# X in four quarters, regrouped loads and a new order of work in an eight-core token and attention kernel

### What is the reference?

```python
patches = xp[:, :, idx, :]                       # 16 time steps, stride 8
xf = jnp.fft.rfft(patches, axis=-2, norm='ortho')
h = concatenate([xf.real, xf.imag]) @ W.T        # tokens
h = jnp.concatenate([h, txt], axis=1)
h = h + attn(_layernorm(h))                      # q, k, v; k2/k2s, kv = k2^T v, v + q2 kv
# ffn(_layernorm(h)): causal attention of 4 heads, then 8 experts
probs = softmax(flat @ router_w.T); tp, ti = top_k(probs, 2)
out = out + weights[:, e:e+1] * ((silu(flat @ w1[e].T) * (flat @ w3[e].T)) @ w2[e].T)
```

### What was edited?

- X is loaded in four quarters of 16 variates, each with its own semaphore, taps, copy, transpose and copy into H. A tap product has 128 columns instead of 256, and there are twice as many.
- The identity matrix leaves the table of constants, and the matrices used first leave the small weights: each has its own load. Behind X now come identity, first weights, text, later weights, remaining constants, expert weights. The rows of the small weights that no stage reads are not loaded.
- `WARM` is 11 instead of 8. Bank 0 (G's) counts as freed at place 0 rather than before it, so the other banks are given out ahead of it.
- `ORDER` is new. It holds 115 dummies in 22 places instead of 196 in 40. None stands before `tap.0`.

```diff
-XCH = 2
+XCH = 4
-WARM = 8
+WARM = 11
+FREED0 = 0
...
 ORDER = """
-    keep.0.12 tap.0 a_stats.0 prep_qk.0 tap2.0 tok_copy.0 tap.1 keep.1.4 tok_turn.0 tap2.1 tok_place.0 keep.2.4 wvo.0 tok_turn.1 a_turn.0 prep_mask.0 a_rstd.0
-    keep.3.8 tok_copy.1 keep.4.12 a_qk.0 keep.5.8 bb.0 a_kr.0 a_norm.0 a_turn.1 wvo_copy.0 cen.0 tok_place.1 prep_id.0 keep.6.4 a_qk.1 keep.7.4 a_bias.0
...
+    prep_qk.0 tap.0 tap2.0 tap.1 tap2.1 tap.2 tap2.2 tok_turn.0 a_kr.0 tok_turn.1 tok_copy.0 tok_copy.1 wvo.0 tap.3 tap2.3 tok_turn.2 tok_turn.3 a_turn.0
+    a_stats.0 tok_copy.2 wvo_copy.0 tok_place.0 tok_place.1 a_rstd.0 bb.0 a_norm.0 tok_copy.3 prep_ln1.0 tok_place.2 tok_place.3 keep.0.6 a_kr.1 a_xT.0 keep.1.4
+    prep_id.0 keep.2.1 a_rstd.1 a_qk.0 a_stats.1 a_rstd.2 a_stats.2 cen.0 a_turn.1 keep.3.1 a_square.0 a_norm.1 a_norm.2 keep.4.6 a_turn.2 a_r.0 a_n2.0
...
-    banks, user, freed = {}, dict.fromkeys(range(8)), dict.fromkeys(range(8), -1)
+    banks, user, freed = {}, dict.fromkeys(range(8)), {0: FREED0, **dict.fromkeys(range(1, 8), -1)}
...
             sp.dma_start(X[:, 0], x[0]).then_inc(z["s_x0"], 16)
             sp.dma_start(X[:, 1], x[1]).then_inc(z["s_x1"], 16)
-            sp.dma_start(cst[:, :], consts).then_inc(z["s_cst"], 16)
-            sp.dma_start(small[:, :], w_small).then_inc(z["s_small"], 16)
+            sp.dma_start(X[:, 2], x[2]).then_inc(z["s_x2"], 16)
+            sp.dma_start(X[:, 3], x[3]).then_inc(z["s_x3"], 16)
+            sp.dma_start(cst[:, K_ID:K_ROT], eye).then_inc(z["s_id"], 16)
+            sp.dma_start(small[0:C + 1, S_QK:S_FFN], w_early).then_inc(z["s_small"], 16)
             sp.dma_start(H[:, TILES - 1, :], txt).then_inc(z["s_txt"], 16)
+            sp.dma_start(small[0:C, S_FFN:S_COLS], w_late).then_inc(z["s_late"], 16)
+            sp.dma_start(cst[:, K_ROT:K_COLS], consts).then_inc(z["s_cst"], 16)
...
             def tok_place(b):
                 ac.wait_ge(z["h_tp"], b + 1)
-                ac.activation(H[:, 4 * b:4 * b + 4, :].rearrange("p (h t) c -> p h t c", h=2),
-                              bank[banks["tok_turn", b][0]][:, 0:4 * C].rearrange("p (t h c) -> p h t c", t=2, h=2), ACT.Copy).then_inc(z["h_copied"], 1)
+                ac.activation(H[:, 2 * b:2 * b + 2, :].rearrange("p h c -> p (h c)"), bank[banks["tok_turn", b][0]][:, 0:2 * C], ACT.Copy).then_inc(z["h_copied"], 1)
...
             def a_stats(n):
-                ve.wait_ge(z["h_copied"], (1, 2, 2)[n])
+                ve.wait_ge(z["h_copied"], (2, 3, 4)[n])
...
                 dst = take(banks["tok_turn", b][0], ("h_copied", b + 1))
-                for t in range(2):
-                    ins = pe.transpose(dst[:, P * t:P * t + P], hfm[:, b, P * t:P * t + P], ident)
-                ins.then_inc(z["h_tp"], 1)
+                pe.transpose(dst[:, 0:P], hfm[:, b, :], ident).then_inc(z["h_tp"], 1)
```

More of the change, by code:

```diff
@@ L104 @@
 ORDER = """
-    keep.0.12 tap.0 a_stats.0 prep_qk.0 tap2.0 tok_copy.0 tap.1 keep.1.4 tok_turn.0 tap2.1 tok_place.0 keep.2.4 wvo.0 tok_turn.1 a_turn.0 prep_mask.0 a_rstd.0
-    keep.3.8 tok_copy.1 keep.4.12 a_qk.0 keep.5.8 bb.0 a_kr.0 a_norm.0 a_turn.1 wvo_copy.0 cen.0 tok_place.1 prep_id.0 keep.6.4 a_qk.1 keep.7.4 a_bias.0
-    prep_ln1.0 a_xT.0 a_turn.2 a_stats.1 a_rstd.1 keep.8.4 a_kv.0 a_square.0 keep.9.4 a_stats.2 a_qk.2 keep.10.4 a_norm.1 a_kv.1 keep.11.4 a_turnq.0 a_rstd.2
-    a_r.0 a_norm.2 scale.0 a_xT.1 keep.12.4 scale.1 a_fourth.0 a_n2.0 scale.2 bb_copy.0 a_r.1 keep.13.4 scale.3 a_r.2 a_n2.1 a_kr.1 keep.14.4 a_bias.1 scale.4
@@ L109 @@
[L109 to L124, removed]
@@ L125 @@
-    hidden.6 hidden.7 gate.4 silu.5 combine.0 combine.1 w_exp.1 gate.5 combine.2 w_best.1 combine.3 silu.6 silu.7 combine.4 hidden.8 r_init.2 w_exp.2 w_best.2
-    gate.6 hidden.9 gate.7 silu.8 weight.0 silu.9 combine.5 combine.6 gate.8 weight.1 hidden.10 gate.9 combine.7 add.0 silu.10 combine.8 hidden.11 gate.10
-    combine.9 weight.2 keep.39.4 gate.11 weight.3 combine.10 add.1 combine.11 silu.11 add.2 weight2.0
+    prep_qk.0 tap.0 tap2.0 tap.1 tap2.1 tap.2 tap2.2 tok_turn.0 a_kr.0 tok_turn.1 tok_copy.0 tok_copy.1 wvo.0 tap.3 tap2.3 tok_turn.2 tok_turn.3 a_turn.0
@@ new lines @@
+    a_stats.0 tok_copy.2 wvo_copy.0 tok_place.0 tok_place.1 a_rstd.0 bb.0 a_norm.0 tok_copy.3 prep_ln1.0 tok_place.2 tok_place.3 keep.0.6 a_kr.1 a_xT.0 keep.1.4
+    prep_id.0 keep.2.1 a_rstd.1 a_qk.0 a_stats.1 a_rstd.2 a_stats.2 cen.0 a_turn.1 keep.3.1 a_square.0 a_norm.1 a_norm.2 keep.4.6 a_turn.2 a_r.0 a_n2.0
+    prep_ffn.0 a_r.1 a_qk.1 a_kv.0 a_n2.1 a_bias.0 a_fourth.0 keep.5.8 keep.6.10 bb_copy.0 a_xT.1 a_square.1 a_fourth.1 a_qk.2 a_xT.2 scale.0 scale.1 a_rq.0
+    a_square.2 a_fourth.2 scale.2 scale.3 a_r.2 scale.4 a_kv.1 keep.7.4 scale.5 keep.8.12 a_turnq.0 a_kv.2 keep.9.7 a_rq.1 a_n2.2 high.0 high.1 kv_sum.0
@@ new lines @@
+    kv_out.0 keep.10.5 prep_mask.0 kv_end.0 a_q2.0 a_turnq.1 b_mix.0 high.2 keep.11.2 a_turnq.2 a_end.0 a_rq.2 b_mix.1 b_mix.2 kv_rsqrt.0 keep.12.10 a_end.1
+    b_turn.0 b_rq.0 b_h1.0 a_end.2 b_stats.0 b_h1.1 b_turn.1 b_hl.0 b_rr.0 b_hl.1 b_h1.2 keep.13.2 b_stats.1 a_bias.1 b_hqT.0 b_hT.0 b_hT.1 b_projk.0 b_hl.2
+    b_rr.1 b_rqc.0 b_projq.0 b_hqT.1 b_turn.2 b_projq.1 b_stats.2 keep.14.8 b_qs.0 b_hT.2 a_kr.2 b_rr.2 b_ropek.0 b_projk.1 b_rq.1 b_rq.2 high.3 b_hqT.2 low.0
+    b_va.0 b_qs.1 b_turnk.0 b_rqc.1 b_rqc.2 b_putk.0 b_projk.2 a_q2.1 b_turnq.0 keep.15.7 b_ropek.1 own_rs.0 b_putq.0 b_projq.2 b_turnk.1 max.0.0 max.1.0
@@ new lines @@
+    max.2.0 a_q2.2 b_ropek.2 b_qs.2 b_putk.1 b_turnq.1 b_putq.1 row_max.0.0 row_max.1.0 row_max.2.0 b_turnk.2 a_bias.2 max.3.0 row_split.0 b_putk.2 b_va.1
+    max.4.0 max.4.1 row_turn.0 row_max.3.0 max.5.0 row_max.4.0 row_max.4.1 b_turnq.2 high.4 row_put.0 max.5.1 score.0.0 score.0.1 b_putq.2 score.0.2 max.6.0
+    max.6.1 row_max.5.0 b_tab.0 row_max.5.1 exp.0.0 exp.0.1 exp.0.2 weigh.0.0 weigh.0.1 weigh.0.2 row_turn.1 b_va.2 b_tab.1 row_split.1 row_put.1 max.7.0
+    max.7.1 max.8.0 y_copy.0 row_max.6.0 row_max.6.1 row_max.7.0 row_max.7.1 score.1.0 score.1.1 score.1.2 score.1.3 score.1.4 exp.1.0 score.1.5 exp.1.1
@@ new lines @@
+    row_max.8.0 scale.6 exp.1.2 b_ropeq.0 exp.1.3 exp.1.4 max.8.1 max.8.2 weigh.1.0 exp.1.5 weigh.1.1 row_max.8.1 weigh.1.2 row_max.8.2 weigh.1.3 weigh.1.4
+    weigh.1.5 row_turn.2 w_out.0 high.5 b_tab.2 b_ropeq.1 b_ropeq.2 score.2.0 score.2.1 score.2.2 score.2.3 row_split.2 row_put.2 score.2.4 score.2.5 high.6
+    y_copy.1 exp.2.0 score.2.6 scale.7 score.2.7 own_d.0 w_x2.0 score.2.8 exp.2.1 exp.2.2 exp.2.3 w_out.1 weigh.2.0 weigh.2.1 weigh.2.2 low.1 low.2 low.3 low.4
+    low.5 low.6 weigh.2.3 weigh.2.4 weigh.2.5 weigh.2.6 low.7 weigh.2.7 weigh.2.8 r_init.0 keep.16.4 r_init.1 w_x2.1 w_out.2 w_norm.0 w_norm.1 exp.2.4 exp.2.5
@@ new lines @@
+    exp.2.6 exp.2.7 w_ft.0 w_ft.1 exp.2.8 w_rs.0 w_rs.1 keep.17.2 keep.18.3 y_copy.2 w_x2.2 high.7 w_exp.0 w_fT.0 w_fT.1 early.0 w_route.0 w_route.1 keep.19.3
+    keep.20.6 early.1 w_rs.2 w_exp.1 w_top.0 w_top.1 w_ft.2 w_norm.2 keep.21.4 w_best.0 w_fT.2 early.2 silu.0 silu.1 silu.2 gate.0 gate.1 hidden.0 hidden.1
+    hidden.2 hidden.3 hidden.4 hidden.5 gate.2 gate.3 w_exp.2 r_init.2 w_route.2 add.0 gate.4 combine.0 combine.1 add.1 silu.3 silu.4 w_top.2 hidden.6 gate.5
+    silu.5 hidden.7 hidden.8 add.2 silu.6 silu.7 silu.8 hidden.9 w_best.1 silu.9 silu.10 w_best.2 weight.0 gate.6 combine.2 gate.7 combine.3 combine.4 hidden.10
@@ L128 @@
+    combine.5 combine.6 combine.7 gate.8 weight.1 combine.8 hidden.11 gate.9 gate.10 weight.2 gate.11 weight.3 combine.9 combine.10 weight2.0 silu.11 combine.11
 """
@@ L162, in plan, with build @@
     return order, banks
-def build(nc, x, txt, w_tok, w_small, w_exp, w_2, dft, consts, out):
+def build(nc, x, txt, w_tok, w_early, w_late, w_exp, w_2, dft, eye, consts, out):
     with ExitStack() as ctx:
@@ L266, in build @@
         bank = [ctx.enter_context(nc.psum_tensor(f"bank{i}", [P, 512], F32)) for i in range(8)]
-        names = """s_x0 s_x1 s_wtok s_cst s_small s_exp s_w2 s_txt s_own s_out
+        names = """s_x0 s_x1 s_x2 s_x3 s_wtok s_id s_cst s_small s_late s_exp s_w2 s_txt s_own s_out
             c_bias c_bf c_rows c_ones c_last c_idr w_small w_ffn w_hi w_split w_ln1 w_ln2 w_cen b_rqt b_rqc b_tab wvo_ready wvo_done bb_ready bb_done warm g_ready g_done
@@ L567, in prep_id @@
             def prep_id(_):
-                ve.wait_ge(z["s_cst"], 16)
+                ve.wait_ge(z["s_id"], 16)
                 ve.tensor_copy(identr[:, :], ident).then_inc(z["c_idr"], 1)
             def prep_mask(_):
+                ve.wait_ge(z["s_id"], 16)
                 ve.wait_ge(z["s_cst"], 16)
@@ L591, in prep_ln1 @@
             def prep_ln1(_):
-                ve.wait_ge(z["s_small"], 16)
+                ve.wait_ge(z["s_late"], 16)
                 ve.tensor_scalar(Wffn, Wffn, ln1_sb, None, ALU.mult).then_inc(z["w_ln1"], 1)
@@ L888, in tap @@
                     pe.wait_ge(z["g_done"], 1)
-                pe.wait_ge((z["s_x0"], z["s_x1"])[b], 16)
```

(11 more changed lines are left out.)

### What does the profiler show before the change?

One profiled execution on the slowest core, in us unless ns is written; L12 is line 12 of the kernel. 1 busy time (PEld: TensorE's weight loads), 2 busy tenths in 40 slices (PEclk: granted clock), 3 DMA queues, 4 the chain that ended last, 5 costly groups with the idle time before them and its releaser, 6 DMA issues.

```text
span 86.1 us, 2132 instructions; the slowest of 8 cores (83.6 to 86.1 us)
## 1 busy us (share of the span) xinstructions
PE 78.6 (91%) x773; PEld 64.0 (74%) x773; DVE 53.8 (63%) x247; ACT 42.1 (49%) x105; POOL 35.0 (41%) x68
## 2 busy tenths in 40 slices
PE   3967899998999999999998999999997999999950
PEld 1336655664979898989996767778766999999940
DVE  0002100039999693899999999933567599999550
ACT  3200000116587756756475596969962598233200
POOL 7960000000020939815857909045014875105820
PEclk9999999999999999999999999999999999999999
DMA  1799999998332000000100000000000000000001
GB/s 21 103 356 291 307 309 314 200 203 198 84 126 113 4 0 0 0 0 0 35 7 0 8 0 8 16 19 0 0 4 8 0 0 0 8 0 0 0 0 34
DMA packets 2074, 5.97 MB, mean 69 GB/s; under 512 B 1088, under 2 KB 1184, under 8 KB 1680
## 3 DMA queue, kind: packets, MB, share of 16 engines
q1 hardware_dynamic: 2064, 5.84, 25.6%
HBM read 5.61 MB, written 0.07 MB: 66 GB/s over the span
## 4 chain that ended last, share of the span: by engine, by line
PE 64%; DVE 13%; ACT 6%; DMA 5%; POOL 5%; issue 3%; POOLq 1%; SPq 1%; DVEq 0%
PE bank L850 14%; PE bank L882 8%; PE bank L1052 6%; DMA Wt<-in_w_tok 5%; PE bank L1035 4%; PE bank L1016 4%; POOL R L429 3%; PE bank L833 3%; PE bank L919 3%; PE bank L975 2%; PE bank L930 2%; PE bank L932 2%; PE bank L1082 2%; ACT SI L555 2%; DVE HH L790 2%
## 5 line engine op out<-in xcount | busy, mean ns | idle before, releaser
L850 PE MATMUL bank<-zeros 128*128 128x128 bf16 x196 | 17.3, 226 | 0.8 <-DVE G L565 0.8
L850 PEld LDWEIGHTS bank<-zeros 128*128 128x128 bf16 x196 | 12.5, 101 | 2.9 <-issue 1.4
L369 POOL TENSOR_TENSOR K2R<-QK,st 128x192 f32<-128x192 f32 x3 | 1.5, 506 | 19.8 <-DVE st L641 19.7
L882 PE MATMUL bank<-X,G 128*64 128x256 f32 x64 | 9.2, 453 | 0.0
L616 DVE BATCH_NORM_STATS2 BN<-H 128x6 f32<-128x64 f32 x18 | 2.8, 209 | 9.8 <-ACT H L461 9.8
L357 POOL TENSOR_TENSOR WL<-WR,WH 128x341 fp32r<-128x341 f32 x8 | 7.2, 908 | 3.8 <-ACT WH L453 3.8
L534 ACT ACTIVATE PR<-bank,bias 128x384 f32<-128x384 f32 (+2 forms) x18 | 8.0, 530 | 1.0 <-PE bank L1035 0.9
L555 ACT ACTIVATE SI<-bank,bias 114x288 f32<-114x288 f32 (+1 forms) x12 | 5.7, 502 | 5.5 <-PE bank L1082 5.4
L1082 PE MATMUL bank<-FT,WH 128*114 128x288 f32 (+5 forms) x30 | 8.1, 302 | 0.1
L882 PEld LDWEIGHTS bank<-X,G 128*64 128x64 f32 x64 | 5.2, 164 | 3.5 <-issue 2.1
L1125 PE MATMUL bank<-W,HH 114*96 114x64 f32 (+2 forms) x78 | 7.8, 252 | 0.0
(11 more groups left out here) (177 smaller groups left out, 184.8 us busy)
## 6 DMA issues: line engine op xcount, KB each, us to landing
X<-in_x SPq DMA_DIRECT2D x2, 1088.0 KB, 9.1
WR<-in_w_exp SPq DMA_DIRECT2D x2, 682.2 KB, 17.7
W<-in_w SPq DMA_DIRECT2D x1, 684.0 KB
cst<-in_consts SPq DMA_DIRECT2D x1, 452.0 KB, 11.8
small<-in_w_small SPq DMA_DIRECT2D x1, 403.0 KB, 14.4
Wt<-in_w_tok SPq DMA_DIRECT2D x1, 315.0 KB
HO<-H SPq DMA_DIRECT2D x3, 24.0 KB, 2.4
DO<-D SPq DMA_DIRECT2D x3, 24.0 KB, 1.8
```

What stands on the lines that cost most here:

```text
L850: pe.matmul(unread[:, 0:P], zeros[:, 0:P], zeros[:, 0:P], start=True, stop=True)
L882: ins = pe.matmul(dst[C * h:C * h + C, 0:half * NPATCH], G[:, i, :], X[:, b, q, half * h:half * h + half, j:j + NPATCH], start=(i == 0), s ...
```

### How fast was the old version?

| | before |
|---|---|
| time, median of 3 runs | 93.82 us (87.52 to 108.04) |
| the profiled execution: time not listed apart; span of its slowest core | 86.1 us |
| spans of the 8 cores | 83.6 to 86.1 us |
| TensorE matmul busy | 78.6 us (91%), 773 instructions |
| VectorE, ScalarE, GpSimd busy | 53.8, 42.1, 35.0 us |
| chain that ended last: TensorE, VectorE, ScalarE, DMA | 64%, 13%, 6%, 5% |
| dummies of line 850, of that chain | 14% |

### What did the forecast say?

The prediction took TensorE's head to set the end where the change acts; head about 1.4 us (1.46 + 0.8 - 0.3 - 0.6) plus 1.1 us later gave 2.5 us, from 87.5 to 85.0 us, range 82.0 to 90.0 us.

### Faster or slower?

Change in run time: +2.0%.

The kernel became slower: 89.35 us, median of five executions (88.90 to 89.39). The kernel before, in the same measurement, ranged from 87.52 to 108.04 us, median 93.82 us. The ratio after/before is 1.0195, 95% interval 1.0153 to 1.0236: slower clear of noise, and open whether by more than 2%.

A forecast was written before the change was run, and what follows sets the result against it.

The forecast's parts named there:

- Removing the twelve dummies ahead of the taps brings 1.46 us: TensorE's head, between G ready and the first tap: twelve dummies of 1.46 us go, a gain of 1.46 us.
- a faster start of the taps 0.8 us: Taps: three more warming dummies may end the slow rate earlier; half of 3.9 against 2.3 us counted, 0.8 us gained.
- Narrow products cost 0.6 us: Taps: 128-column products need twice the weight loads, estimated as a loss of 0.6 us.
- The longer path from taps to statistics costs 0.3 us: Before the first statistics: transposes half as long, path one short ScalarE copy longer, a loss of about 0.3 us.
- Head together 1.4 us: TensorE's head to the first statistics: 1.46 + 0.8 - 0.3 - 0.6, a gain of about 1.4 us.
- 81 fewer dummies bring 1.1 us later: Later stages: 81 fewer of 196 dummies are 5 us of TensorE time, most of it replaced waiting; 1.1 us counted.
- The strongest way to the other side: Attention or expert stage: TensorE idles more, falls to slow level, matmuls up to twice as long, 90 us; slower by over 2%: 0.15.
- the price of 20 dummies: Last row of the stretches: 1.30 us for 20 dummies, giving 65 ns for each dummy removed.
- the forecast 2.5 us: Whole kernel: sum of the head's gain of about 1.4 us and the later 1.1 us; faster by over 2%: 0.57.

### Why was the prediction wrong?

The forecast was 85.0 us, from 87.5; measured was 89.35 us, 2% slower than the kernel before. That 89.35 us lies within the stated 82 to 90 us is luck: what brought it there isn't in the forecast.

**The main cause of the outcome is TensorE's granted clock.** In the profiled execution of the first measurement it fell to 0.81, in the middle of the taps (the products of G with X), at 12 to 13.5 us, on six of eight cores, and stayed there to the end. The means of the other four executions, 0.83 to 0.84 on all cores or on six of eight, say the same. Six cores of the profiled execution needed 69.0 to 69.1 us from the statistics of the second group of tiles (the second statistics, at 17.6 to 18.6 us) to the end of the span; cores 4 and 5, which ran the same program at the same time at 1.00, needed 64.7 and 64.8 us. That is 4.4 us, more than the change brought. When the changed kernel, unaltered, was measured again, four cores of the profiled execution fell, for 6 us only, and the executions in which its cores ran alike took 85.65 and 86.88 us beside 87.81 and 88.92 us for the kernel before. So the lasting low clock isn't a property of the instructions alone.

Step by step:

- *Removing the twelve dummies ahead of the taps brings 1.46 us, a faster start of the taps 0.8 us.* Right over the eight cores: on average the taps began at 8.2 instead of 9.6 us, and three quarters of them took 5.7 instead of 6.5 us. Too small for the slowest core, core 1: there the taps began at 7.79 instead of 10.28 us and took 5.85 instead of 7.30 us. Its G was ready at 7.37 instead of 8.83 us, because the forty products that make G ran at the full rate (1.48 instead of 2.49 us) and began 0.44 us earlier. On average G was ready no earlier. The three more warming dummies made the products faster, but also let them begin later (at 5.8 instead of 5.3 us on average; on four cores not before 6.13 us).
- *Narrow products cost 0.6 us.* Wrong: cutting the products of the kernel before in two gave 1.008 (0.994 to 1.023), and 96 narrow records ran in 5.46 us where 48 wide ones took 5.40.
- *The longer path from taps to statistics costs 0.3 us.* It cost 0.8 us on core 1 (13.64 to 15.45 us against 17.58 to 18.59 us) and more on others, 1.2 us on core 4, and not by the additional copy. The identity matrix, which landed at about 14.2 us, was waited for (0.63 us on core 1). Behind it VectorE waited for the first small weights, whose preparation the new order puts ahead of the statistics. The forecast had the head end with TensorE; after the change it ended with these loads. No run put the statistics ahead of that preparation again, so what that would give back is open.
- *Head together 1.4 us.* Mis-sized for the slowest core: 3.1 us to the first statistics there. Over the eight cores it was 1.75 us; most of the difference is the 0.6 us that the narrow products didn't cost.
- *81 fewer dummies bring 1.1 us later.* This step failed. From the first statistics to the end core 1 took 67.5 us before, and cores 4 and 5, at full clock, 67.3 us after: 0.2 us. From the second statistics all eight cores took 64.2 to 64.3 us before, and those at full clock 64.7 and 64.8 us after. TensorE did have less to do: between 32 and 50 us it was busy 17.54 us before, and 15.70 and 16.05 us on cores 4 and 5 after. What it had less to do turned into waiting. No run took dummies out of the old order, so their part and that of the new order aren't separated. The size of what went was taken too low as well: on core 4 the dummies were busy 16.7 us before and 9.0 us after, 7.7 us less and not 5, and the stretch of 1.30 us used as the price of 20 dummies holds 24 records.
- *The strongest way to the other side: TensorE idles more and falls to the slow level, 90 us.* The size was near and the mechanism wrong. TensorE was busy 91% of the span, as before; 0.81 is between the 1.2 and 2.4 GHz levels and came while it was busiest, and no core of that execution was at 0.50 between the first tap and its last products.

So the step that decided was that the clock of the trace before would hold: the sum took it as given, and no term or rival had all cores of a die reduced while busy. At that clock the balance of core 1 would have been -3.8 and +0.4 us, about 82.7 us of span, and the cores that kept it show 83.0 and 83.4 us. Against 86.1 us for the slowest core before, the 83.4 us are 2.7 us less, near the forecast 2.5 us. That nearness is partly luck, since a larger head on the slowest core made up for the missing gain later.

What brings the short fall is only bounded. With 8 warming dummies in the changed kernel four cores started slowly and none fell to 0.81, on the same chip on which with 11 four cores fell; with 11 in the kernel before two fell. But on another chip two kernels with 11 (the changed one with twelve dummies ahead of the taps, and the one before with narrow products) showed none, with all eight cores at the full rate at the start. Three cores of a die at the full rate were not enough in the kernel with 8. Each of these is one profiled execution. Kernel and chip weren't separated there, and why the fall lasted in the first measurement stays open.

### What carries over to other kernels?

Read the span and the granted clock of every core before any stage: two cores of one execution at different clocks price the clock by themselves, and the start of a common stage splits head from rest. Judge a gain on the average of the cores as well as on the slowest one, as a core that started slowly before shows more than the change gives. A change that lets every core start dense products at once should be judged on more than one chip, with the sum given at both clocks. Take dummies out for what they block, not for what they last. When the taps end earlier, ask which load the next stage waits for.

### What did the runs show of the hardware?

- A reduced clock can reach part of a die: in the profiled execution of the changed kernel cores 6 and 7 stood at 0.81 for about 74 us beside cores 4 and 5 at 1.00; a second of the five executions has the same means (0.84 beside 0.995 to 1.00).
- The eight cores of one program start at different rates. In the kernel before, between 10 and 12 us, three cores ran 20 to 22 tap records and five ran 11 to 15, although three of the five show a granted clock of 1.00. Records per microsecond told the rate; that column didn't. With 11 warming dummies all eight were at the full rate by the first tap, in each profiled execution.
- One core can sit at 0.50, the 1.2 GHz level, while it is busy: core 4 of the changed kernel with twelve dummies ahead of the taps ended at 92.1 us instead of 83. Its stretches:

```profile
20.00:32.00 12.00, 11.50 (x118) 1.00 0.24 74
32.00:50.00 18.00, 17.70 (x116) 0.51 0.02 5
50.00:65.00 15.00, 14.88 (x96) 0.67 0.03 7
```
